# A one-hot adjacency build: 16 destinations per window, accumulated in eight PSUM banks that TensorE picks with a register

**Profiler page.** One profiled execution on the slowest core, in us unless ns is written; L12 is line 12 of the kernel. 1 busy time (PEld: TensorE's weight loads), 2 busy tenths in 40 slices (PEclk: granted clock), 3 DMA queues, 4 the chain that ended last, 5 costly groups with the idle time before them and its releaser, 6 DMA issues.

```text
span 3591.4 us, 61211 instructions
## 1 busy us (share of the span) xinstructions
PE 2631.1 (73%) x21650; PEld 1800.7 (50%) x21650; DVE 2669.9 (74%) x6481; ACT 746.7 (21%) x1463; POOL 2147.8 (60%) x2362
## 2 busy tenths in 40 slices
PE   4567667888797577777777767798776776776777
PEld 2222223644563355655555555676555555555566
DVE  7999998444523478888878788766887887878787
ACT  2798997311331300000000000153000000000000
POOL 2999997000000377777777777413777777777771
PEclk8788998999898776566666665798656666666658
DMA  1000000000000211111111111112111111111111
GB/s 54 1 1 1 1 1 6 2 1 1 1 2 1 60 54 53 54 54 53 53 54 54 54 54 53 43 76 75 54 54 54 53 53 54 54 54 54 54 53 33
DMA packets 76111, 138.01 MB, mean 38 GB/s; under 512 B 29902, under 2 KB 44640, under 8 KB 75810
## 3 DMA queue, kind: packets, MB, share of 16 engines
q0 software_dynamic: 53120, 108.90, 11.0%
q1 hardware_dynamic: 18934, 24.46, 1.9%
q10 hardware_dynamic: 3756, 0.73, 0.1%
HBM read 116.35 MB, written 17.62 MB: 37 GB/s over the span
## 4 chain that ended last, share of the span: by engine, by line
PE 33%; DMA 26%; POOL 26%; issue 7%; DVE 6%; ACT 1%; ACTq 1%; DVEq 0%; POOLq 0%
DMA adj<-table,adj 26%; POOL lo_hot L646 13%; PE banks L525 13%; POOL adj L672 12%; PE banks L452 10%; PE banks L569 2%; PE banks L581 2%; PE banks L614 1%; PE banks L435 1%; DVE stats L1143 1%; PE banks L391 1%; PE banks L439 1%; PE banks L554 1%; PE banks L420 1%; DVE zT L1226 1%
## 5 line engine op out<-in xcount | busy, mean ns | idle before, releaser
L525 PE MATMUL banks<-adj 128*128 128x129 f16 x13280 | 1496.4, 286 | 606.9 <-DMA adj<-table,adj 575.9
L672 POOL DMA_INDIRECT adj<-table,adj x1660 | 1570.8, 946 | 539.1 <-PE banks L525 288.3
L525 PEld LDWEIGHTS banks<-adj 128*128 128x128 f16 x13280 | 1158.0, 130 | 949.8 <-DMA adj<-table,adj 928.8
L1337 DVE TENSOR_TENSOR adj<-adj,banks 128x516 f32 x1660 | 1146.7, 691 | 411.2 <-PE banks L525 360.0
L1321 DVE TENSOR_SCALAR adj<-adj 128x512 f16<-128x512 f16 x1660 | 682.4, 411 | 0.0
L646 POOL TENSOR_SCALAR lo_hot<-minus_iota,zT 128x128 f16<-128x128 f16 x652 | 497.4, 781 | 1.1 <-PE banks L408 0.6
L408 PE MATMUL banks<-hi_hot,lo_hot 128*128 128x400 f16 x1172 | 344.2, 379 | 166.7 <-POOL lo_hot L646 75.7
L452 PE MATMUL banks<-adj,split 128*128 128x512 f16 x1750 | 349.7, 364 | 70.1 <-DVE split L1169 70.1
L1069 DVE TENSOR_SCALAR hi_hot<-iota,zT 128x400 f16<-128x400 f16 x1172 | 357.2, 344 | 0.0
L653 POOL MEMSET adj<- 128x1548 f16 x1 | 1.4, 1387 | 524.0 <-PE banks L452 524.0
L408 PEld LDWEIGHTS banks<-hi_hot,lo_hot 128*128 128x128 f16 x1172 | 113.9, 100 | 396.7 <-DVE hi_hot L1069 157.7
(11 more groups left out here) (209 smaller groups left out, 1712.0 us busy)
## 6 DMA issues: line engine op xcount, KB each, us to landing
adj<-table,adj POOLq DMA_INDIRECT x1660, 2.5
table<-adj SPq DMA_DIRECT2D x25, 512.0 KB, 2.6
table<-split SPq DMA_DIRECT2D x6, 256.0 KB, 2.3
out_dram<-xres SPq DMA_DIRECT2D x6, 256.0 KB
adj<-in_L_gnn_W_dram SPq DMA_DIRECT2D x1, 1024.0 KB, 7.8
adj<-in_L_gnn_W_dram SPq DMA_DIRECT2D x2, 512.0 KB, 9.6
adj<-scr_index SPq DMA_DIRECT2D x1, 830.0 KB
scr_index<-adj SPq DMA_DIRECT2D x1, 512.0 KB
```

Source lines behind the costliest of these rows:

```text
L525: m = e.matmul(ps[:, g * CH // 2:g * CH // 2 + b - a], hot[:, s, g * P:g * P + P], gath[:, s, a:b], start=(q == 0), stop=(q == 1), skip_gr ...
L672: e.indirect_dma_start(gath[:, s, 0:2 * D], None, table, bass.IndirectOffsetOnAxis(ap=index[:, which, j:j + 1].bitcast(U32), axis=0)).then ...
L1337: e.tensor_tensor(a, a, ps[:, :].rearrange("p (g d) -> p g d", g=G)[:, :, 0:D + 1], ALU.add).then_inc(accumulated, 1)
```

**Timings so far.**

| | before |
|---|---|
| median of 3 runs | 3593.03 us |
| the profiled execution, its time | 3593.24 us |
| its span in the trace | 3591.4 us |
| busy in the span: TensorE, VectorE, GpSimd, ScalarE | 73%, 74%, 60%, 21% |
| mean granted TensorE clock, share of full | 0.744 |
| 300 to 400 us of the span: matmuls, VectorE, GpSimd and ScalarE busy | 235, 94.73, 99.87, 89.78 us |
| the two gathers of the relation layer (GpSimd DMA issues, L672), all | 1570.8 us |

**Computes.**

```python
x = layernorm(x + L0(x, src, dst))   # 3 x: segment_sum(w * (h @ W)[dst], src) + b, norm, relu
x = layernorm(x + L1(x, src, dst))   # segment_sum((x @ W.T + b)[src], dst)
x = layernorm(x + L2(x, src, dst))   # segment_sum(x[src], dst), then two dense layers
x = layernorm(x + L3(x, src, dst, edge_type))   # mean per (dst, relation) of (h @ W[relation])[src]
```

**Patch.** Windows have 16 columns, and GA (two steps per sum) is gone: steps fall to JA = 782 + 196 - 1 = 977, with 196 windows. Each window is summed wholly in one of eight PSUM banks, used in turn. ScalarE writes zeros into a bank, TensorE adds all steps of a window to it, and ScalarE copies it to its own 16 columns of `adj`, all 25 blocks at once, without an add. The bank is a register's value on TensorE: at each step it shifts a word by the step's bit, masks it and adds the result to `window`. The words hold 24 bits each and are loaded once; VectorE makes them from the plan. TensorE waits until `window` banks have been zeroed, and ScalarE until as many steps have been done as a second row says, which is counted by a small matmul. `lo_hot` is made on GpSimd for 2 of 5 groups and on VectorE for 3 of 5; `adj` is no longer zeroed, and the adjacency's plan is made before the relation layer's.

```diff
-WA, WA_LOG2, GA = 8, 3, 2
+WA, WA_LOG2 = 16, 4
 WR, WR_LOG2 = 64, 6
 REGS = 32
-ACT_SHARE = (4, 9)
+POOL_SHARE = (2, 5)
+BITS = 24
...
+    NWA = -(-N // WA)
+    JA = T + NWA - 1
...
-        pair = [ctx.enter_context(nc.psum_tensor(f"banks{i}", [P, 2 * CH], F32)) for i in range(4)]
-        bank = [pair[i // 2][:, i % 2 * CH:(i % 2 + 1) * CH] for i in range(8)]
+        banks = ctx.enter_context(nc.psum_tensor("banks", [P, 8, CH], F32))
+        bank = [banks[:, i, :] for i in range(8)]
+        pair = [banks[:, 2 * i:2 * i + 2, :].rearrange("p a b -> p (a b)") for i in range(4)]
...
-        wcol = zT[0:1, 2 * JA:2 * JA + JA // GA].bitcast(I32)
+        NWORD = -(-JA // BITS)
+        win_row = zT[0:1, 2 * JA:3 * JA]
+        end_row = zT[0:1, 3 * JA:3 * JA + NWA].bitcast(I32)
+        word_row = zT[0:1, 3 * JA + NWA:3 * JA + NWA + NWORD].bitcast(I32)
+        assert 3 * JA + NWA + NWORD <= NP
...
-        LG = 2 * GA
-        NLO, NHI, NST = 4, 8, 2
-        AHEAD_LO, AHEAD_HI = 2, 6
-        NC = NB * WA * GA
-        NG_LO = JA // LG
-        assert JA % LG == 0
+        till = carve([P, TB, NWA // 2], F16)
+        moved = carve([1, NWORD, BITS])
+        weight = carve([1, BITS])
+        word_f = carve([1, NWORD])
+        assert NWA % 2 == 0
+
+        LG = 4
+        NLO, NHI, NWIN = 8, 8, 8
+        AHEAD_LO, AHEAD_HI = 5, 6
+        NC = NB * WA
+        NG_LO = -(-JA // LG)
...
-        PICKS = [(1, a0, min(CH, JR - a0)) for a0 in range(0, JR, CH)]
-        NREL = len(PICKS)
-        PICKS += [(0, a0, min(CH, JA - a0)) for a0 in range(0, JA, CH)]
+        PICKS = [(0, a0, min(CH, JA - a0)) for a0 in range(0, JA, CH)]
+        NADJ = len(PICKS)
+        PICKS += [(1, a0, min(CH, JR - a0)) for a0 in range(0, JR, CH)]
+        NREL = len(PICKS) - NADJ
...
-        def by_act(g):
-            return g * ACT_SHARE[0] % ACT_SHARE[1] < ACT_SHARE[0]
-
-        act_groups = [g for g in range(NG_LO) if by_act(g)]
-        pool_groups = [g for g in range(NG_LO) if not by_act(g)]
-        turn_of = {g: i for i, g in enumerate(act_groups)}
-        pool_of = {g: i for i, g in enumerate(pool_groups)}
+        def by_pool(g):
+            return g * POOL_SHARE[0] % POOL_SHARE[1] < POOL_SHARE[0]
+
+        def steps_of(g):
+            return range(g * LG, min((g + 1) * LG, JA))
+
+        pool_groups = [g for g in range(NG_LO) if by_pool(g)]
+        low_at, made = {}, {True: 0, False: 0}
+        for g in range(NG_LO):
+            made[by_pool(g)] += len(steps_of(g))
+            low_at[g] = made[by_pool(g)]
...
+            e.wait_ge(till_set, TB)
+            for b in range(TB):
+                rws = P if b < TFULL else TLAST
+                m = e.matmul(bank[0][0:1, 0:NWA], ones16[0:rws, :], till[0:rws, b, :], start=(b == 0), stop=(b == TB - 1))
+            m.then_inc(till_sum, 1)
+            e.wait_ge(ends_row, 1)
...
-            for g in range(NG_LO):
-                if by_act(g):
-                    e.wait_ge(low_act, turn_of[g] + 1)
-                else:
-                    e.wait_ge(low_pool, LG * (pool_of[g] + 1))
-                if g >= 4:
-                    e.wait_ge(staged, g - 3)
-                elif g == 0:
-                    e.wait_ge(planned, 1)
-                for m in range(LG):
-                    j, q = g * LG + m, m % GA
-                    e.wait_ge(high, j + 1)
-                    e.matmul(pair[g % 4][:, m // GA * CH:m // GA * CH + NC], lo_hot[:, g % NLO, m, :],
-                             hi_hot[:, j % NHI, :], start=(q == 0), stop=(q == GA - 1)).then_inc(crossed, 1)
+            words = [e.alloc_register(f"moves{i}") for i in range(NWORD)]
+            window, step, least = (e.alloc_register(n) for n in ("window", "window_step", "least_free"))
+            e.wait_ge(words_set, 1)
+            for i in range(0, NWORD, REGS):
+                n = min(REGS, NWORD - i)
+                e.load(words[i:i + n], word_row[:, i:i + n])
+            e.reg_mov(window, 1)
+            for j in range(JA):
+                g = j // LG
+                if j % LG == 0:
+                    e.wait_ge(low_pool if by_pool(g) else low_dve, low_at[g])
+                if j % 2 == 0:
+                    e.wait_ge(high, min(j + 2, JA))
+                if j:
+                    e.reg_alu(step, words[j // BITS], j % BITS, ALU.logical_shift_right)
+                    e.reg_alu(step, step, 1, ALU.bitwise_and)
+                    e.reg_add(window, window, step)
+                e.reg_alu(least, window, 1, ALU.max)
+                e.wait_ge(window_free, least)
+                c = e.snap(window, min_val=1, max_val=NWA) % NWIN
+                e.matmul(banks[:, bass.ds(c, 1), 0:NC].rearrange("p o n -> p (o n)"), lo_hot[:, g % NLO, j % LG, :],
+                         hi_hot[:, j % NHI, :], start=False, stop=True, skip_group_check=True).then_inc(crossed, 1)
...
-            e.memset(flat[:, plan_end:free_end], 0.0).then_inc(rest_zero, 1)
-            e.wait_ge(planned, 1)
-            e.wait_ge(plan_out, 48 * NREL)
-            e.memset(flat[:, cut:plan_end], 0.0).then_inc(plan_zero, 1)
+            for k in range(BITS):
+                e.memset(weight[:, k:k + 1], float(2 ** k)).then_inc(weight_set, 1)
             e.iota(iota[:, :], pattern=[[1, NC]], base=0, channel_multiplier=0,
                    allow_small_or_imprecise_dtypes=True).then_inc(iotas_set, 1)
             e.iota(minus_iota[:, :], pattern=[[-1, P]], base=0, channel_multiplier=0,
                    allow_small_or_imprecise_dtypes=True).then_inc(iotas_set, 1)
             e.wait_ge(iotas_set, 2)
+            e.wait_ge(planned, NADJ)
...
-            def distances(g, k):
-                i = turn_of[g]
-                if k == 0 and i >= 2:
-                    e.wait_ge(low_act, i - 1)
-                j = g * LG + k
-                e.activation(dist[:, i % 2, k * P:(k + 1) * P], iota[:, 0:P], ACT.Abs, bias=nlo[:, j:j + 1],
-                             scale=1.0).then_inc(low_dist, 1)
-
-            def low_hots(g):
-                if g >= NLO:
-                    e.wait_ge(crossed, (g - NLO + 1) * LG)
-                e.wait_ge(low_dist, LG * (turn_of[g] + 1))
-                e.activation(lo_hot[:, g % NLO, :, :].rearrange("p k i -> p (k i)"), dist[:, turn_of[g] % 2, :], ACT.Relu,
-                             bias=1.0, scale=-1.0).then_inc(low_act, 1)
-
-            e.wait_ge(planned, 1)
-            e.wait_ge(iotas_set, 1)
-            for g in act_groups[:2]:
-                for k in range(LG):
-                    distances(g, k)
-            for g in range(AHEAD_LO):
-                if by_act(g):
-                    low_hots(g)
-            due = [(act_groups[2], k) for k in range(LG)]
-            reach = 2
-            for g in range(NG_LO):
-                if g + AHEAD_LO < NG_LO and by_act(g + AHEAD_LO):
-                    low_hots(g + AHEAD_LO)
-                    if reach + 1 < len(act_groups):
-                        reach += 1
-                        due += [(act_groups[reach], k) for k in range(LG)]
-                for item in due[:2]:
-                    distances(*item)
-                due = due[2:]
-                e.wait_ge(crossed, LG * (g + 1))
-                if g >= NST:
-                    e.wait_ge(added, 2 * (g - NST) + 2)
-                e.activation(stage[:, g % NST, :, :], pair[g % 4][:, :].rearrange("p (h c) -> p h c", h=2)[:, :, 0:NC],
-                             ACT.Copy).then_inc(staged, 1)
+            for i in range(NWIN):
+                b = (i + 1) % NWIN
+                if b == 1:
+                    e.wait_ge(sums_read, len(PICKS) - 1)
+                if b == 4:
+                    e.wait_ge(sums_read, len(PICKS))
+                e.activation(bank[b][:, 0:NC], steps16[:, 0:NC], ACT.Copy, scale=0.0).then_inc(window_free, 1)
+            e.wait_ge(planned, NADJ)
+            e.wait_ge(plan_out, 48 * NREL)
+            e.wait_ge(ends_row, 1)
+            end_regs = [e.alloc_register(f"window_end{i}") for i in range(REGS)]
+            least = e.alloc_register("least_crossed")
+            for w in range(NWA):
+                k = w % REGS
+                if k == 0:
+                    n = min(REGS, NWA - w)
+                    e.load(end_regs[0:n], end_row[:, w:w + n])
+                e.reg_alu(least, end_regs[k], 1, ALU.max)
+                e.wait_ge(crossed, least)
+                v = bank[(w + 1) % NWIN][:, 0:NC]
+                e.activation(adj[:, :, w * WA:(w + 1) * WA], v.rearrange("p (h n) -> p h n", n=WA), ACT.Copy).then_inc(evicted, 1)
+                if w < NWA - NWIN:
+                    e.wait_ge(evicted, w + 1)
+                    e.activation(v, v, ACT.Copy, scale=0.0).then_inc(window_free, 1)
...
+            e.tensor_tensor(ends[:, 1, :], ends[:, 0, :], tcol[:, :], ALU.subtract).then_inc(own_dve, 1)
+            e.wait_ge(own_dve, own.up())
+            for b in range(TB):
```

(143 more changed lines are left out.)

**After the run.** About level: a run takes 0.44% less time than it did.

The changed kernel takes 3577.59 us (median of 6 runs, 3575.43 to 3578.55), the kernel before 3593.74 us in the same session (6 runs, 3590.59 to 3594.85). The ratio is 0.9956, with a 95% interval of 0.9943 to 0.9969: faster by 0.44%, or 16.2 us. The forecast was 3526 us, a saving of 67 us; the measured time lies 52 us above it.

A forecast was written before the change was run, and what follows sets the result against it. The prediction took GpSimd to bound the adjacency's steps before and TensorE's sequencer after. From 3593 us it took 57 us for the steps and 10 us for planning, giving about 3526 us, range 3450 to 3615 us.

The forecast's parts named there:

- GpSimd bounds the stage before, at 0.424 us a step; 1172 steps become 977: Adjacency's steps before the change: GpSimd, busy 471.3 of 472 us, sets the pace; 977 steps remain after.
- GpSimd is no longer the bound, and VectorE needs 0.38 to 0.42 us a step: Adjacency's steps after: GpSimd's 391 lo_hot tiles take 299 us, VectorE's work 371 to 410 us in all.
- TensorE's sequencer becomes the new limit: Adjacency's steps after: some eight register operations a step make it the bound, 440 us for 977 steps, 57 us less.
- A register operation costs 50 ns or less and the step 0.45 us: TensorE's adjacency steps: an estimate from at most 72 ns per register loaded on VectorE; 977 steps take 440 us.
- Planning gets 10 us shorter: Planning: loses the third adjacency piece, about 6 us, and a 7.4 us memset; gains a few microseconds for packed words and ends.
- The other side at 3672 us: TensorE's adjacency steps: 72 ns per register operation, not overlapping matmul issue, stage 586 us; slower by over 0.2% had chance 0.19.
- The range of 3450 to 3615 us: Whole kernel's forecast time, around 3526 us; chances 0.75 faster by over 0.2%, 0.06 within 0.2%, 0.19 slower.

**Why the kernel got faster by 16 us and not by 67.**

The main cause: in the changed kernel every step of TensorE carries four register instructions, TensorE's sequencer handles them one after the other between two matmuls, and a step takes 0.50 us. Without them, with banks and waits as constants (a kernel that leaves out that windows follow the plan), the step took 0.372 us and the whole kernel 3449.4 us. With them it took 3577.6 us. So the rest of the change is worth about 142 us against the kernel before (3591.9 us beside these runs), and choosing the bank by register gives back 128 us of it. With the register arithmetic put back beside constant banks, its results used by no matmul, the kernel took 3532.2 us: 83 of the 128 us are the arithmetic alone. The other 45 us belong to the register wait, the register address, one more instruction and windows that follow the plan, and their shares are open.

- *GpSimd bounds the stage before, at 0.424 us a step; 1172 steps become 977.* Right. At the old pace 195 fewer steps would have saved 83 us; the pace went to 0.501 us, and (977 x 0.501) - (1172 x 0.424) = -7 us is what was left.
- *GpSimd is no longer the bound, and VectorE needs 0.38 to 0.42 us a step.* Right in order and a little high in size. GpSimd idled 197.6 us in 430; with TensorE freed from the registers VectorE was busy without a gap at 0.372 us. The 0.26 us for one `hi_hot` at the low end stood in no row; eight in a row then took 1.95 us, 0.24 us each.
- *TensorE's sequencer becomes the new limit.* Right as a mechanism. With half the columns in each matmul the kernel took 3574.0 us, so the array and its clock did not set the pace.
- *A register operation costs 50 ns or less and the step 0.45 us.* This step failed; the step of 0.45 us is the term of the sum that was too small. The bound behind it was an idle time of 2.29 us for loading 32 registers on VectorE, 72 ns each. The step was 0.05 us longer than forecast, and 977 x 0.05 = 49 us is nearly the whole error of 52 us: the stage took 489 us from its first matmul's start to its last's (96.9 to 585.6 us) instead of 440.
- *Planning gets 10 us shorter.* Right: the first matmul of the steps starts at 96.9 us instead of 106.5, 9.6 us earlier. The 7.38 us memset and the third piece went, the packed words came with 3.8 us and a wait of 3.4 us for the relation plan's store.
- *The other side at 3672 us, with 72 ns for each of eight operations and 0.6 us a step.* The price of one was higher and the number lower; two more masks alone would have gone past it, to 3757 us. A cost that no row priced called for more weight near "no change" than the forecast gave it.
- *The range of 3450 to 3615 us* held the time, and faster by over 0.2% was the likeliest outcome; but a saving of 67 us was forecast and 16 came.

On one point the trace and the Trainium skill can be laid side by side: the page "Advanced Engine Details and Errata", section "Sequencer and Instruction Queues", says that while microcode executes a control instruction, other engine instructions can be read and queued. No run here shows such reading ahead or rules it out. What they show is that it does not lift the limit: with constant banks and idle register arithmetic the matmuls needed no register, and still no weight load from 96 to 440 us started less than 0.41 us after the one before, with "issue" as what held it.

**What to carry to other kernels.**

Count an engine's register instructions per step as work of that engine, from the built program, and price them by adding one or two of them and reading the step; here one was worth 0.095 us, a fifth of the 0.45 us that was forecast for the step. Count its waits too: an instruction that only waits, for a semaphore long reached, went with 0.11 us more at every fourth step. Where a stage is shortened by taking work off two engines, work out the sequencer of the third before the change is made, for its time shows in no busy share: the sign is idle time put down to "issue" while all other engines wait for this one. A choice that repeats for about five steps, as the bank does here, could be computed once for several steps instead of at each; that was not tried.

**What the runs showed of the hardware.**

A plain register instruction on TensorE, a mask, added 0.095 us to a step of 0.50 us. It did not overlap with the issue of the next matmul, and three register instructions held the matmuls 0.41 us or more apart even when no matmul used their results. It did overlap with the array's work: half the columns left the step as it was.

The granted clock was at 0.50, the 1.2 GHz level, already in the 7 us before the stage, when TensorE was almost idle, and with matmuls singly every 0.50 us it stayed there to the end of the stage.

```profile
90.00:97.00 7.00, 0.06 (x1) 0.06 (x1) 3.56 (x19) 1.33 (x4) 0.00 (x0) 0.50 0.20 70
```

With constant banks it began the stage at 0.50 too, but it was at 1.00 in all of 100 to 115 us and 0.93 to 1.00 over the stage's longer stretches, with the same matmuls every 0.372 us in bursts. With the arithmetic put back, every 0.459 us, it was 0.54 to 0.60. In the kernel before, mostly pairs at 0.424 us a step on average, it was 0.88 in 300 to 400 us. The lower level cost this stage nothing, as the run with half the columns shows: same step, same clock. The Trainium skill's page "TensorE: Matmul & The Clock Gate", in the part on the clock gate, names the same two levels of the gate, 1.2 and 2.4 GHz, with nothing between. The traces agree: cut into 2 us, the stretch of 200 to 300 us with constant banks shows 1.00 in 40 of its 50 slices, 0.50 in 3 and values between in 7, so its 0.94 is a mean over time at both.

The busy share of TensorE misled: 96% while it was the sequencer that was full. It fell to 69% with half the columns at an unchanged pace.
